# Two transformer layers on one core: V and the maxima's turn exchanged, VectorE's order in slot 6, the second layer's weights, the opening and the end

## The chip, the core and the metric

One core of a Trainium2 chip runs the whole program. Times are microseconds of device time of one execution, from the first instruction to the last. Each run of a kernel gives one time, and the median of the runs counts. One execution was also recorded by the hardware profiler: the profile and the trace come from that one.

## What is computed

Two layers stand one after the other on x of 32 sequences, 256 tokens, 256 channels, in float32. Cut to what matters:

```python
# layer 0, for each sequence b, time_emb = cond_1024[b]
nx = ada_rmsnorm(x, time_emb, w_norm1, ...)        # rms norm, gain and shift from a small network
q, k, v = (nx @ w + b for w, b in (q, k, v))       # 16 heads of 16 channels
q, k = rope(q), rope(k)
probs = softmax(q @ k.T / sqrt(16))
x = x + (probs @ v) @ wo + bo
nx = ada_rmsnorm(x, time_emb, w_norm2, ...)
x = x + (gelu(nx @ w_gate) * (nx @ w_up)) @ w_down # 1024 hidden channels
# layer 1
h = sln(x, w)                                      # layer norm, gain and shift from w
q, k, v = split(h @ Wqkv.T + bqkv)
h1 = (softmax(q @ k.T) / 16 @ v) @ Wp.T + bp + x
out = sln(h1, w) + h1
```

## The kernel before, in words

A job is one sequence in one layer: jobs 0 to 31 are the first layer, jobs 32 to 63 the second. The program is a software pipeline over jobs. Step i works on several jobs at once: scores and V of job i, transposed scores, exponentials and the products with V of job i-1, normalization and output projection of job i-2, the feed-forward part of jobs i-3 and i-4, and projections and norms of jobs i+1 and i+2. Each step has eight slots, one per pair of heads; a slot on TensorE begins with `scores` (line 343) and `scores_t` (line 364). Steps 3 to 34 are `long_step`, from 35 (`SHORT`) on `short_step`; job 0's start, `second_step` (i = 1) and `third_step` (i = 2) are written out one by one.

The order on every engine is written by hand: each of the blocks for TensorE, VectorE, ScalarE, GpSimd and SyncE is a list of calls in its own order, and semaphores join them. An engine that waits holds all that stands behind it in its list; SyncE's list is the queue of DMAs.

Products are made exact to float32 by splitting each operand in a high and a low part (`exact`, three products, lines 289 to 291). So most results are first rounded on ScalarE (`norm_highA`, `qk_higher`, `hid_higher`, `attn_high`) and then subtracted on VectorE (`norm_lowA`, `qk_lower`, `hid_lower`, `attn_low`).

Three PSUM banks are shared by all projections. `take_bank` makes TensorE wait until the last user of a bank is done with it. In long steps bank 0 holds the second q/k projection (`q1`), then V, then a gate and ups 1 and 2; bank 2 holds the turned input (`TA`, read by `affineA` into nfA), then the turned maxima of the step (`mB`, written by `max_turn`, copied by `take_m` into mxT). So V of job i waits for ScalarE's biases of job i's second q/k (`qk_bias`; in layer 1 VectorE's `qk1_lower`), and the turn of the maxima waits for ScalarE's `affineA`. `project_qk(i+1, 1)` in slot 7 takes bank 0 after `gate_up(i-3, 2)`, the product of gate and up 2 on VectorE.

Queries and keys of a job are laid out for the scores in the stack (two in a ring), by 12 DMAs per job from qk_hl: `build_stack(j, 0)` for slots 0 to 3 and `build_stack(j, 1)` for slots 4 to 7. For pairs in `UPPER_BY_ACT` ScalarE issues three of the six. `swap` moves q and k across partitions for the rotation (4 DMAs), `max_rows` brings the turned maxima into the stack for `scores_t`.

The first layer's attention weights lie in wh[0] and wl[0]; the second layer's are loaded over them in three parts during steps 31 and 33 (`load_w1`), rounded by ScalarE (`high_w1`, line 1190) and subtracted by VectorE (`low_w1`, line 912). Step 31 is `i == B - 1`. In the last steps there are no scores any more: step 64 (`i == JOBS`) has only transposed scores and what follows; step 67 (`LAST_ITERATION`) finishes job 63.

## Time and profile before

| | us |
|---|---|
| runs | 1861.80, 1865.75, 1864.84 |
| median | 1864.84 |
| profiled execution | 1861.39 |
| its span | 1859.6 |
| TensorE busy | 1786.1 (96%) |
| VectorE busy | 1395.4 (75%) |
| ScalarE busy | 1325.3 (71%) |
| GpSimd busy | 445.0 (24%) |

The mean granted clock of TensorE is 0.985 of full speed. The page gives busy time by engine, the span in 40 slices, the chain of work that ended last, and the costliest groups of instructions. Starts of products on TensorE overlap: a product's own time is about 0.28 us, but the next starts 0.12 us later. So the starts tell how fast it goes. Where the scores of a slot start tells how long the slot before it took. A bracket at a row's end is the idle time before it, with what ended it.

### The profile page before, as it was taken

Reading aid. Unit: us, or ns where it says so; the run is one execution under the profiler, and the core shown is the slowest. Engines: PE = TensorE matmul, PEld = TensorE weight load, DVE = VectorE, ACT = ScalarE, POOL = GpSimd, SP = SyncE. Lnnn points to the kernel's source line nnn. Section 1 sums busy time; section 2 is a strip of 40 time slices with the busy share of each in tenths; the row PEclk is TensorE's granted clock in tenths of the full one; section 3 lists DMA queues with packets and bytes.
Section 4 is the critical chain, followed back from the end, with each engine's and each line's share of the span. In section 5 each row is a group of like instructions: output and inputs, shape, how many; then the busy total and the mean of one; then the engine's idle time right before and its main releaser. Section 6 shows DMA issues by size and latency. Waiting matters only on the chain.

```text
span 1859.6 us, 45201 instructions
## 1 busy us (share of the span) xinstructions
PE 1786.1 (96%) x17232; PEld 1461.2 (79%) x17232; DVE 1395.4 (75%) x2521; ACT 1325.3 (71%) x2131; POOL 445.0 (24%) x388
## 2 busy tenths in 40 slices
PE   7789999999999999999999998999999999999996
PEld 6568888888888888888888887888777777777774
DVE  5877777777777777777777775666888888888885
ACT  3576777677766777676777675676787888878775
POOL 1313222323232222323222322000111111111113
PEclk8899999999999999999999998999999999999998
DMA  7744535454444444444544453434777777777773
GB/s 174 163 71 81 94 80 88 92 90 84 85 91 88 88 89 88 82 91 87 92 81 86 89 92 84 79 74 79 151 136 152 137 153 141 147 145 148 140 144 72
DMA packets 133446, 196.58 MB, mean 106 GB/s; under 512 B 21553, under 2 KB 57681, under 8 KB 132850
## 3 DMA queue, kind: packets, MB, share of 16 engines
q1 hardware_dynamic: 132018, 192.13, 53.4%
q8 instruction: 140, 2.29, 0.6%
q10 hardware_dynamic: 1216, 1.57, 0.6%
q14 instruction: 72, 0.59, 0.1%
HBM read 49.86 MB, written 25.23 MB: 40 GB/s over the span
## 4 chain that ended last, share of the span: by engine, by line
PE 43%; issue 31%; DMA 10%; SPq 6%; POOL 4%; DVE 3%; ACT 3%; POOLq 0%; ACTq 0%; DVEq 0%
PE d_banks L289 10%; PE d_banks L291 9%; PE d_banks L290 9%; DMA stack<-qk_hl 8%; SPq L1654 5%; PE s_pair L343 5%; PE o_bank L375 5%; PE d_banks L295 4%; PE t_pair L364 2%; DVE mx L739 2%; POOL rstdb L1515 1%; ACT qk_hl L1250 1%; POOL gated L1548 1%; POOL qk_sw L1548 1%; DMA qk_sw<-qk 1%
## 5 line engine op out<-in xcount | busy, mean ns | idle before, releaser
L739 DVE TENSOR_REDUCE mx<-s_pair 128x4 f32<-128x1024 f32 x508 | 621.4, 1223 | 207.3 <-PE s_pair L343 201.9
L1199 ACT ACTIVATE probs<-t_pair 128x1024 f32<-128x1024 f32 x508 | 521.4, 1026 | 247.8 <-PE t_pair L364 241.2
L289 PE MATMUL d_banks<-nbh,wh 128*128 128x256 f32 x1024 | 299.5, 292 | 0.9 <-DVE qk_hl L872 0.7
L290 PE MATMUL d_banks<-nbh,wl 128*128 128x256 f32 x1024 | 288.5, 282 | 0.0
L291 PE MATMUL d_banks<-nbl,wh 128*128 128x256 f32 x1024 | 287.4, 281 | 0.0
L343 PE MATMUL s_pair<-stack 48*128 48x256 f32 x2032 | 257.9, 332 | 28.0 <-DMA stack<-qk_hl 18.5
L375 PE MATMUL o_bank<-probs,val 128*17 128x256 f32 x4096 | 274.2, 386 | 2.7 <-ACT probs L1199 2.7
L343 PEld LDWEIGHTS s_pair<-stack 48*128 48x128 f32 x2032 | 152.9, 186 | 109.2 <-DMA stack<-qk_hl 26.6
L289 PEld LDWEIGHTS d_banks<-nbh,wh 128*128 128x128 f32 x1024 | 193.3, 189 | 33.5 <-issue 29.3
L364 PE MATMUL t_pair<-stack 49*128 49x256 f32 x2032 | 203.9, 279 | 1.9 <-ACT probs L1199 1.7
L290 PEld LDWEIGHTS d_banks<-nbh,wl 128*128 128x128 f32 x1024 | 193.3, 189 | 0.0
L291 PEld LDWEIGHTS d_banks<-nbl,wh 128*128 128x128 f32 x1024 | 193.2, 189 | 0.0
L1537 POOL TENSOR_TENSOR qk_sw<-qk_sw,rope 128x512 f32<-128x512 f32 x63 | 110.0, 1745 | 279.7 <-DMA qk_sw<-qk 279.7
L375 PEld LDWEIGHTS o_bank<-probs,val 128*17 128x17 f32 x4096 | 94.6, 97 | 88.9 <-ACT probs L1199 3.3
L289 PE MATMUL d_banks<-nah,wh 128*128 128x256 f32 x512 | 158.4, 309 | 4.4 <-ACT gated L1278 1.7
L364 PEld LDWEIGHTS t_pair<-stack 49*128 49x128 f32 x2032 | 158.4, 188 | 2.8 <-ACT probs L1199 2.2
L289 PE MATMUL d_banks<-wh,hid_h 128*128 128x256 f32 x512 | 148.3, 290 | 0.0
L291 PE MATMUL d_banks<-nal,wh 128*128 128x256 f32 x512 | 146.4, 286 | 0.0
L290 PE MATMUL d_banks<-nah,wl 128*128 128x256 f32 x512 | 146.0, 285 | 0.0
L290 PE MATMUL d_banks<-wh,hid_l 128*128 128x256 f32 x512 | 144.5, 282 | 0.0
L291 PE MATMUL d_banks<-wl,hid_h 128*128 128x256 f32 x512 | 144.4, 282 | 0.0
L1515 POOL TENSOR_TENSOR rstdb<-msb,mhalf 128x2 f32<-128x2 f32 x64 | 45.1, 704 | 332.8 <-DVE msb L774 189.2
(138 smaller groups left out, 3769.9 us busy)
## 6 DMA issues: line engine op xcount, KB each, us to landing
stack<-qk_hl SPq DMA_DIRECT2D x756, 128.0 KB, 4.7
qk_sw<-qk SPq DMA_DIRECT2D x256, 64.0 KB, 2.0
x_in<-in_x SPq DMA_DIRECT2D x32, 256.0 KB, 3.4
x_res<-in_x SPq DMA_DIRECT2D x32, 256.0 KB, 2.7
mid<-x_rowed SPq DMA_DIRECT2D x32, 256.0 KB, 4.9
mid_n<-x_nrm SPq DMA_DIRECT2D x32, 256.0 KB, 3.4
x_in<-mid_n SPq DMA_DIRECT2D x32, 256.0 KB, 6.4
x_res<-mid SPq DMA_DIRECT2D x32, 256.0 KB, 5.6
```

The lines of the kernel that those rows point to most:

```text
L289: mm(o, ah, bh, start=start and k == 0, stop=False, skip_group_check=True)
L290: mm(o, al, bh, start=False, stop=False, skip_group_check=True)
L291: last = mm(o, ah, bl, start=False, stop=stop and k == len(pairs) - 1, skip_group_check=True)
L295: return mm(o, a, ident[:, :], start=True, stop=True, is_transpose=True)
L343: last = mm(banks[par][:, q * S:(q + 1) * S], stack[p0:p0 + ROWS, r, sl, 0, q * P:(q + 1) * P], stack[p0:p0 + ROWS, r, sl, 1, :], start=Tr ...
L364: last = mm(banks[par][:, k * S:(k + 1) * S], stack[p0:p0 + ROWS + 1, r, sl, 1, k * P:(k + 1) * P], stack[p0:p0 + ROWS + 1, r, sl, 0, :], ...
L375: last = mm(o_bank[32 * h:32 * h + HD + 1, 0:S], val[:, j % VALS, k, 4 * g + h, :], probs[:, g % 2, k, h, :], start=k == 0, stop=k == TT - ...
L739: V.tensor_reduce(mx[:, half, :, s::HALF].rearrange("p q c -> p c q"), pair[:, :, :].rearrange("p c (q k) -> p c q k", q=TT), AX_X, ALU.ma ...
L1199: A(probs[:, g % 2, :, h:h + 2, :].rearrange("p k j q -> p j k q"), pair[:, :, :].rearrange("p c (k q) -> p c k q", k=TT), ACT.Exp, scale= ...
L1515: G.tensor_tensor(rstd[1][:, :], ms[1][:, :], mhalf[:, :], ALU.pow).then_inc(n.rstdB, 1)
L1537: G.tensor_tensor(qk_sw[:, t, :, :], qk_sw[:, t, :, :], rope[:, 1:2, :].broadcast_to([P, 2, S]), ALU.mult).then_inc(n.sins, 1)
L1654: sp.dma_start(*stack_piece(j, t, par, piece)).then_inc(n.stack1 if t else n.stack0, 16)
```

## The change

In the order of the blocks:

- `UPPER_BY_ACT` has one pair more, (2, 1): ScalarE issues the upper half of the second part of stack 2, in slot 0 of `third_step`, and SyncE issues `build_stack(2, 1)` ahead of `swap(3, 1)`.
- TensorE, `third_step`: `turnA(4)` moves from the end of slot 7 to slot 6. VectorE's `scaleA(4)` moves to slot 5, ScalarE's `affineA(4)` to slot 6 ahead of `high_half(2, 1)`, and `attn_high(0)` goes ahead of `high_half(2, 0)`.
- VectorE: in `second_step` `low_half(1, 0)` and `times_cos(2, 0)` change places; before it `qk_lower(1, 1)` and `maxima(0, 7)` go ahead of `sumsA(3)`.
- `long_step`, slot 0: TensorE does `project_v(i)` ahead of `max_turn(i - 1, 1)`, ScalarE `take_v(i)` ahead of `take_m(i - 1, 1)`.
- `long_step`, slot 6, VectorE: `scaleB(i - 2)` and `gate_up(i - 3, 2)` go ahead of `hid_lower(i - 3, 1)`.
- Step 31: `high_w1(0)`, `low_w1(0)` move to slot 2 and `high_w1(1)`, `low_w1(1)` to slot 5, from slots 0, 1 and 2.
- Step 64: scaling of job 60's row, three copies of the outputs and the rounding of job 62's attention move from ScalarE to VectorE. The last sum of job 63 moves from GpSimd to VectorE and is done in two parts, each with a store of its own.

```diff
@@ -36,7 +36,7 @@
 SHARED = 3
-UPPER_BY_ACT = ((0, 0), (0, 1), (1, 0), (2, 0))
+UPPER_BY_ACT = ((0, 0), (0, 1), (1, 0), (2, 0), (2, 1))
@@ -505,10 +505,10 @@
                     if sl == 0:
+                        if on(i):
+                            project_v(i)
...
                             max_turn(i - 1, 1)
-                        if on(i):
-                            project_v(i)
@@ -577,9 +577,10 @@
                         project_out(0)
+                    if sl == 6:
+                        turnA(4)
...
                         turnB(0)
-                        turnA(4)
@@ -830,6 +831,33 @@
 
+            def last_take_o(g):
+                wait(dve, n.pv_made, JOBS - 1, 4, g + 1)
+                if g == 0:
+                    wait(dve, n.o_turned, JOBS - 2, 2, 2)
+                V.tensor_copy(oT[:, g, :], o_bank[:, 0:S]).then_inc(n.o_taken, 1)
+
+            def last_attn_high():
+                j = JOBS - 2
+                o = bank(j, "oT")
+                wait(dve, n.a_turned, j, 1, 1)
+                wait(dve, n.out_made, j - 1, 1, 1)
+                V.tensor_copy(ath[:, :, :], o[:, :].rearrange("p (t n) -> p t n", t=KT)).then_inc(n.a_high, 1)
+
+            def last_scale_row():
+                j = JOBS - 4
+                wait(dve, n.scaledB, j, 2, 2)
+                wait(dve, n.rstdB, j, 1, 1)
+                for tt in range(TT):
+                    V.tensor_scalar(x_ffn[:, tt, :], x_ffn[:, tt, :], rstd[1][:, tt:tt + 1], None, ALU.mult)\
+                     .then_inc(n.scaled_row, 1)
+
+            def last_finish(tt):
+                j = JOBS - 1
+                wait(dve, n.scaled_row, j - B, 2, tt + 1)
+                wait(dve, n.shifted, j - B, 1, 1)
+                V.tensor_tensor(out_of(j)[:, tt, :], out_of(j)[:, tt, :], x_ffn[:, tt, :], ALU.add).then_inc(n.finished, 1)
+
@@ -916,9 +944,9 @@
                     if sl == 0:
+                        low_half(1, 0)
+                    if sl == 1:
                         times_cos(2, 0)
-                    if sl == 1:
-                        low_half(1, 0)
@@ -950,9 +978,9 @@
                         qk_lower(3, 1)
+                        scaleA(4)
...
                         moments(0, 1, n.msB, True)
-                        scaleA(4)
@@ -971,8 +999,6 @@
                             times_cos(i, 1)
-                        if i == B - 1:
-                            low_w1(0)
@@ -990,7 +1016,7 @@
                         if i == B - 1:
-                            low_w1(1)
+                            low_w1(0)
@@ -1017,13 +1043,14 @@
                             qk_lower(i + 1, 0)
+                        if i == B - 1:
+                            low_w1(1)
                     if sl == 6:
-                        if on(i - 3, 0):
-                            hid_lower(i - 3, 1)
...
                             gate_up(i - 3, 2)
+                            hid_lower(i - 3, 1)
@@ -1044,6 +1071,8 @@
                             norm_lowA(i + 1)
+                        if i == JOBS:
+                            last_scale_row()
@@ -1058,6 +1087,8 @@
                             qk1_lower(i + 1, 0)
+                        if i == JOBS:
+                            last_take_o(0)
@@ -1068,13 +1099,23 @@
                             qk1_lower(i + 1, 1)
+                        if i == JOBS:
+                            last_take_o(1)
...
                             moments(i - 3, 1, n.msB, False)
+                        if i == JOBS:
+                            last_attn_high()
...
                             attn_low(i - 2)
-                    if sl == 6 and on(i - 3):
-                        gainB(i - 3)
+                    if sl == 6:
+                        if i == JOBS:
+                            last_take_o(2)
+                        if on(i - 3):
+                            gainB(i - 3)
+                if i == LAST_ITERATION:
+                    for tt in range(TT):
+                        last_finish(tt)
@@ -1139,10 +1180,10 @@
             maxima(0, 6)
+            qk_lower(1, 1)
+            maxima(0, 7)
...
             moments(3, 0, n.msA, True)
-            qk_lower(1, 1)
-            maxima(0, 7)
@@ -1328,20 +1369,21 @@
                         take_m(1, 1)
+                        build_stack_upper(2, 1)
...
                     if sl == 3:
+                        attn_high(0)
                         high_half(2, 0)
-                        attn_high(0)
...
                     if sl == 6:
+                        affineA(4)
...
                         affineB(0)
-                        affineA(4)
@@ -1356,12 +1398,10 @@
                             take_o(i - 2, 3)
+                        if on(i):
+                            take_v(i)
...
                             take_m(i - 1, 1)
-                        if on(i):
-                            take_v(i)
-                        if i == B - 1:
-                            high_w1(0)
@@ -1369,8 +1409,8 @@
                             qk_higher(i, 1)
-                        if i == B - 1:
-                            high_w1(1)
+                    if sl == 2 and i == B - 1:
+                        high_w1(0)
@@ -1394,6 +1434,8 @@
                             qk_higher(i + 1, 0)
+                        if i == B - 1:
+                            high_w1(1)
@@ -1414,7 +1456,7 @@
                         qk1_higher(i + 1, 1)
-                    if sl == 5 and on(i - 2):
+                    if sl == 5 and on(i - 2) and i != JOBS:
@@ -1432,18 +1474,18 @@
                             norm_highA(i + 1)
-                        if on(i - 4, 1):
+                        if on(i - 4, 1) and i != JOBS:
                             scale_row(i - 4)
-                    if sl == 2 and on(i - 1):
+                    if sl == 2 and on(i - 1) and i != JOBS:
...
                             take_m(i, 0)
-                        if on(i - 1):
+                        if on(i - 1) and i != JOBS:
...
                             scaleN(i - 4)
-                    if sl == 6 and on(i - 1):
+                    if sl == 6 and on(i - 1) and i != JOBS:
@@ -1570,7 +1612,7 @@
             def short_step(i):
-                if on(i - 4, 1):
+                if on(i - 4, 1) and i < LAST_ITERATION:
@@ -1666,8 +1708,10 @@
                 else:
-                    wait(sp, n.finished, j - B, 1, 1)
-                    sp.dma_start(tokens(out, j - B), out_of(j)).then_inc(n.out_stored[j % 2], 16)
+                    for tt in range(TT if j == JOBS - 1 else 1):
+                        part = slice(tt, tt + 1) if j == JOBS - 1 else slice(0, TT)
+                        wait(sp, n.finished, j - B, 1, tt + 1)
+                        sp.dma_start(tokens(out, j - B)[:, part, :], out_of(j)[:, part, :]).then_inc(n.out_stored[j % 2], 16)
@@ -1776,8 +1820,8 @@
             swap(3, 0)
+            build_stack(2, 1)
             swap(3, 1)
-            build_stack(2, 1)
@@ -1794,7 +1838,7 @@
             for parity in range(2):
-                sp.wait_ge(n.out_stored[parity], 16 * B // 2)
+                sp.wait_ge(n.out_stored[parity], 16 * (B // 2 + parity))
```

## Rows read from the trace of the kernel before

**Rows 1.** The page, part 1: busy time, share of the span and instructions of each engine

```profile
PE 1786.1 (96%) x17232; PEld 1461.2 (79%) x17232; DVE 1395.4 (75%) x2521; ACT 1325.3 (71%) x2131; POOL 445.0 (24%) x388
```

**Rows 2.** Busy time by stretches: stretch, length, busy of each engine, TensorE's clock, DMA

```profile
89.00:105.70 16.70, 11.29 (x85) 7.56 (x85) 10.76 (x23) 7.51 (x11) 6.45 (x6) 0.70 0.61 139
...
139.60:1131.60 992.00, 979.10 (x9234) 842.40 (x9234) 729.71 (x1423) 708.82 (x1106) 291.50 (x243) 1.00 0.46 87
1131.60:1179.30 47.70, 41.04 (x342) 34.50 (x342) 25.54 (x46) 26.85 (x43) 7.03 (x6) 0.89 0.35 78
```

**Rows 3.** Time line (start, us, instruction), slot 0 of steps 5, 17, 21, 29

```profile
176.13 0.50 PE L343 MATMUL s_pair<-stack 48*128 48x256 f32 x4 [0.27 <-DMA stack<-qk_hl]
...
177.96 0.27 PE L295 MATMUL d_banks<-ident,mx 128*16 128x128 f32 x1
...
617.30 0.50 PE L343 MATMUL s_pair<-stack 48*128 48x256 f32 x4 [0.23 <-DMA stack<-qk_hl]
...
618.00 1.03 ACT L1215 ACTIVATE nfA<-d_banks,mod 128x256 f32<-128x256 f32 x2
...
619.18 0.27 PE L295 MATMUL d_banks<-ident,mx 128*16 128x128 f32 x1
...
622.34 0.50 PE L343 MATMUL s_pair<-stack 48*128 48x256 f32 x4
...
764.65 0.50 PE L343 MATMUL s_pair<-stack 48*128 48x256 f32 x4 [0.88 <-DMA stack<-qk_hl]
...
766.31 0.28 PE L295 MATMUL d_banks<-ident,mx 128*16 128x128 f32 x1
...
769.38 0.50 PE L343 MATMUL s_pair<-stack 48*128 48x256 f32 x4
...
1058.07 0.50 PE L343 MATMUL s_pair<-stack 48*128 48x256 f32 x4 [0.25 <-DMA stack<-qk_hl]
...
1059.92 0.27 PE L295 MATMUL d_banks<-ident,mx 128*16 128x128 f32 x1
```

**Rows 4.** Chain that ended last, in order of time, end of step 17

```profile
648.74 5.19 DMA stack<-qk_hl
...
653.98 0.52 PE s_pair L343 x4
```

**Rows 5.** Time line of TensorE, slot 1 of step 17: eight turns of the outputs

```profile
625.97 1.04 PE L295 MATMUL d_banks<-ident,oT 128*128 128x128 f32 x8
```

**Rows 6.** Time line of SyncE's queue, slot 0 of step 17: rows of the maxima

```profile
621.80 1.16 SPq L1660 DMA_DIRECT2D stack<-mxT  x2
```

**Rows 7.** Time line, step 17: VectorE's slot 6 and TensorE's projection in slot 7

```profile
648.27 0.69 DVE L893 TENSOR_TENSOR hid_l<-gated,hid_h 128x512 fp32r<-128x512 f32 x1 [0.41 <-ACT hid_h L1285]
...
649.40 1.28 DVE L888 TENSOR_TENSOR gated<-gated,d_banks 128x512 f32<-128x512 f32 x2
...
650.23 0.36 PE L289 MATMUL d_banks<-nah,wh 128*128 128x256 f32 x1
```

**Rows 8.** Time line of TensorE, slot 0 of step 32, which begins at 1179.33

```profile
1181.29 0.27 PE L295 MATMUL d_banks<-ident,mx 128*16 128x128 f32 x1 [0.24 <-ACT nfA L1215]
```

**Rows 9.** Time line of ScalarE, step 31: rounding of the second layer's weights

```profile
1139.97 1.06 ACT L1190 ACTIVATE wh<-w 128x1024 fp32r<-128x1024 f32 x1 [4.10 <-DMA w<-in_w_all]
...
1152.40 0.63 ACT L1190 ACTIVATE wh<-w 128x512 fp32r<-128x512 f32 x1 [9.42 <-DMA w<-in_w_all]
```

**Rows 10.** Time line, step 2: SyncE's queue and TensorE

```profile
80.42 3.86 SPq L1654 DMA_DIRECT2D stack<-qk_hl  x6
...
89.02 0.80 PE L343 MATMUL s_pair<-stack 48*128 48x256 f32 x4 [3.04 <-DMA stack<-qk_hl]
...
102.37 1.11 PE L295 MATMUL d_banks<-ident,xn 128*128 128x128 f32 x4 [2.25 <-DVE xn L792]
...
104.69 1.09 PE L295 MATMUL d_banks<-ident,x_in 128*128 128x128 f32 x4 [1.20 <-ACT nfB L1229]
```

**Rows 11.** Time line of GpSimd, the last sum

```profile
1855.77 1.26 POOL L1554 TENSOR_TENSOR gated<-gated,x_ffn 128x512 f32<-128x512 f32 x1 [1.08 <-ACT x_ffn L1300]
```

## The prediction

> **What bounds the kernel now.** The page's first part comes first: TensorE is busy for 96% of the span [rows 1], so an edit gains only where TensorE waits, where its clock is at the lower level, or where it does less. Next, the view of busy time by stretches, cut where the scores of a slot begin on TensorE, says where that is [rows 2]. The 27 steps 4 to 30 take 992.0 us, 36.74 each, with 979.1 busy and the clock at full speed: little to take per step, but 27 times. Step 31 takes 47.7 us, 11 more than its neighbours, at a mean clock of 0.89. The last stretch of step 2 takes 16.7 us with 11.3 busy, at 0.70.
>
> Then one step by the time line of each engine [rows 3]. The turn of the maxima (the 16-column product from mx) in slot 0 starts 1.88 us after the scores where step 17 begins (617.30 to 619.18). After step 21's late start, when ScalarE was ahead, it starts 1.66 us after them (764.65 to 766.31). So about 0.2 us is a wait, though the view names none. What ends it is ScalarE's normalized rows (nfA), 618.00 to 619.03, whose bank the turn takes over. I read this for every step: the first is step 5 (1.83), the last step 29 (1.85), and in steps 5 to 30 only 12, 21 and 30 start it at 1.66. From scores to scores slot 0 lasts 5.04 us in step 17 and 4.73 in step 21 [rows 3]; over steps 5 to 30 the excess above 4.73 adds up to 6.6 us.
>
> The second wait is at a step's end. The chain runs from slot 5 over ScalarE's rounding and six DMA issues of SyncE to a transfer of 5.19 us, whose landing releases the next scores [rows 4]; the scores wait 0.23 to 0.27 us for it in a typical step [rows 3]. Its length is set from slot 5 on, so a gain ahead of slot 5 is kept, but one in slots 6 and 7 only lengthens this wait.
>
> **The change part by part.**
>
> *Slot 0, V ahead of the turn (steps 3 to 34).* V's bank is freed by ScalarE's biases, which end before nfA starts, so V waits for neither. The 6.6 us go. But the turn now stands between two groups of 256-column products instead of behind the 17-column ones. There it was nearly free: clear steps need nothing extra for it. Between full products it takes its own slot; the nearest row is a group of eight turns in 1.04 us, 0.13 each, with 0.11 between starts inside a group [rows 5]. The bounds are 0 and 0.13; I take 0.11, as the row has the same neighbours. Net over steps 4 to 30: 6.6 - 27 x 0.11 = 3.6 us (3.1 to 6.6).
> The Trainium skill (TensorE: Matmul & The Clock Gate, Back-to-back issue gap) gives about 81 ns for a 128-column product in a stream with its weight loads. By that the turns would cost 2.2 us and the net would be 4.4; the trace has 0.11 to 0.13, which is used.
> The turned maxima reach ScalarE 1.1 us later, as it copies V first. SyncE issues their two rows at 621.80 now [rows 6], 4.5 us into the step, kept there by the DMAs ahead. The copy will end about 4.1 us into it (V's product 1.45 us, the turn, V's copy 0.6, the turn's 0.25). So SyncE's queue, with six stack DMAs behind, hardly moves: 0 to 0.3 us, hidden, since those six wait for a later rounding.
>
> *Slot 6, scaling and product ahead of the subtraction.* VectorE now waits for hid_h (0.41), does the subtraction at 648.27, and only at 649.40 the two products of 1.28 us [rows 7]. The first ends at about 650.05. TensorE's next projection takes over that bank and starts at 650.23 [rows 7], some 0.27 us later than behind a similar group of turns. Moved up, the scaling starts at about 647.8 and the product is out by 649.1, a microsecond earlier. ScalarE's tail of the step moves up by up to 1 us too, which would by itself remove the wait of slot 0: the two edits aim at one wait and do not add. The 0.27 us in slot 7 lie in the shadow of the transfer, so in steps 4 to 30 I cost them at nothing; if that cover were thinner they would be worth up to 27 x 0.27 = 7 us. The postponed subtraction ends near 649.8; its reader, the down projection in slot 7, starts near 651.7, so it costs nothing. In steps 31 to 34 no rope stands in front and the transfer is early. There 0.27 is real in slot 7 of 31 to 33, and slot 0 of 32 to 34 lasts 5.2 us (turn at 1181.29, 1.96 into the step, a wait named this time [rows 8]); at 4.73 + 0.11 that is 0.37 x 3. VectorE's subtraction for the second projection, which V then waits for, moves up with ScalarE. Together 1.1 + 0.5 (32, 33) = 1.6 us (0.3 to 2.2).
>
> *The second layer's weights (step 31).* ScalarE's two copies stand idle for 4.10 and 9.42 us for their loads [rows 9], VectorE's maxima queue behind, TensorE stops and its clock falls. Copies and subtractions now come in slots 2 and 5, at about +11.8 and +27.6 us of the step. The loads go out at +3.3 and about +12.6, and took about 5 us each, so both have landed. The work stays: 1.06 + 0.63 on ScalarE, about as much on VectorE. It falls into idle time (VectorE has over 2 us behind its sums in slot 2); if all of it stood on the path it would cost 3.6. The first layer-two projection needs the bank of the second gelu, now about 1 us later, within 0.1 of when it is wanted. The step becomes like step 32 after the change, 36.7 - 0.37 - 0.27 = 36.1: 47.7 - 36.1 = 11.6 us (8.0 to 11.8), clock included.
>
> *Opening.* SyncE issues the second half of stack 2 at 80.42 for 3.86 us, behind eight swap DMAs, and scores of slot 4 wait 3.04 us for it until 89.02 [rows 10]. It moves ahead of four swaps, and three of the six go over ScalarE. What it needs (the last turned scores of job 0) is there at about 77.3, so SyncE's three are out by 79.2. ScalarE's start at 81.0 and hold it for 1.9 us, at SyncE's 0.64 an issue; the next exponential slips from 81.4 to 83.0, which moves TensorE to 86.7 for slot 4, where it was ready at about 86.0. With a landing of 4.2 to 5.3 us behind 82.95 the scores start at 87.2 to 88.3: 0.8 to 1.8 us. Behind this wait the clock is at its lower level (mean 0.70 from here to the step's end [rows 2]); if the shorter wait keeps it up, the 5.9 us of slot 4 become 3.3, so 0 to 2.5, and I take 1.2.
> The Trainium skill (DMA: Bandwidth & Descriptors, Issuing engines are not separate DMA queues) holds that a second issuing engine saves only the time of issuing. By that ScalarE's share is worth 3 x 0.64 = 1.9 us of issue less its own 1.6 of delay, next to nothing, and the gain is that of the order.
> The turn for job 4 moves from behind job 0's (104.69, after waits of 2.25 and 1.20 [rows 10]) to slot 6, where TensorE is idle. Slot 7 then has one turn and no second wait: 105.7 - 103.4 = 2.3, less 0.3 as VectorE's scaling for it delays the last maximum: 2.0 (1.5 to 2.4). The remaining swaps on VectorE in step 1 exchange waits of like size, and turn_attn's early copy only keeps the output projection on time: -0.3 to 0.3. Less time at the lower clock in step 3: 0 to 1.3, taken as 0.4. Sum 4.9 us (2.0 to 7.5).
>
> *End.* At i = 64 five passes leave ScalarE, but TensorE's written order (the turn of the outputs between the third and fourth scores) holds each next exponential; 0.1 us. In the last iteration GpSimd's sum takes 1.26 us from 1855.77, and the store goes out right behind it [rows 11]. In two parts on VectorE the first runs beside ScalarE's second scaling, and the second part (half of a 128x512 product, which took 0.64 [rows 7]) ends near 1856.2: 0.8. Together 0.9 (0.3 to 1.5; a second store's issue, 0.34, is the loss counted).
>
> **Sum**: 3.6 + 1.6 + 11.6 + 4.9 + 0.9 = 22.6 us. The profiled execution took 1861.4 us (span 1859.6), so 1838.8. It is 3.4 us under the median of the runs, 1864.84, and next to the fastest; from the median it is 1842.2. I forecast 1841.0.
>
> **The rivals.**
> (a) *More comes through* (0.18). The turn hides behind V, the transfer lands earlier as its chain moves up, or the opening keeps full clock. For it: where the transfer was early (step 24's slot 7 lasted 4.90, not 5.15) the step got shorter. Against it: the chain from slot 5 is 13.5 us in nearly all steps. Worth 3 to 10 us: 1831 to 1838.
> (b) *Only the weights and little else* (0.22). The net of slot 0 is eaten by the turn and by the transfer, and ScalarE's issues give back the opening's gain. For it: one wait has two cures, and a transfer waits behind each step. 11.6 + 0.9 + 2 to 5: 1845 to 1850.
> (c) *The wait only moves* (0.05). In step 31 copies stand ahead of the gelus and TensorE's banks wait for them, or V finds its bank taken: the weights bring 6, the rest 2 to 4: 1853 to 1857.
> (d) *Slower* (0.03). The later turn holds SyncE's queue, and six stack DMAs behind it land after slot 4's scores. They are issued from about 8.7 us into the step, so this decides from a turned copy later than about 7.5, against 4.1 expected; each step would then lose what it is later by, and with 1 us in 30 steps the 30 us outweigh the rest: 1872. The present issue at 4.5 [rows 6] speaks against it.
>
> **How the numbers follow.** The forecast, 1838 to 1845, has 0.52. The range of 8 in 10 leaves the top of (b), (c), (d) and the bottom of (a) out: 1833 to 1849. About 0.2% (3.7 us) is what a measurement of this kernel tells from no change: faster 0.95, same 0.02, slower 0.03.
>
> **What would show it.** Steps 5 to 30: V 1.7 us after the scores, the turn about 3.2, slot 0 near 4.84, the step near 36.5, and a wait for the stack transfer grown to about 0.5. If slot 7 falls under 5.0 us, (a) holds. Step 31: 36 us at full clock, no wait of the weight copies. Scores of slot 4 in step 2 near 88, step 3's start near 101. Last store about 0.8 us closer to the end of the projection. I would be wrong if the named chain from slot 5 were longer or shorter than 13.5 us, or if the step stayed at 36.7.

## The result, and the profile after

The changed kernel takes 1845.44 us (median of five runs, 1843.49 to 1846.65) where the kernel before takes 1864.54 (five runs, 1858.05 to 1865.75): a ratio of 0.990, interval 0.988 to 0.992, 19 us faster. The forecast was 1841.0 with a range of 1833 to 1849. The profiled execution of after has a span of 1842.4 us, 17.2 less than before's 1859.6, and this table tells where they lie; the forecast's sum was 22.6.

| stretch | before | after | moved | forecast |
|---|---|---|---|---|
| start of step 4 (opening) | 139.60 | 140.64 | +1.0 | -4.9 |
| steps 4 to 30 | 992.0 | 987.8 | -4.2 | -3.6 |
| step 31 | 47.70 | 36.25 | -11.5 | -11.6 |
| steps 32 to 34 | 109.6 | 108.4 | -1.2 | -1.6 |
| steps 35 to 62 | 522.1 | 522.3 | +0.2 | 0 |
| job 63 to the end | 48.5 | 47.0 | -1.5 | -0.9 |

One term missed, the opening. Busy time by stretches of after (stretch, length, busy of PE, PEld, DVE, ACT, POOL, TensorE's clock, DMA share, GB/s), to be read beside [rows 2]:

```profile
92.96:106.32 13.36, 9.27 (x86) 5.92 (x87) 11.04 (x25) 7.67 (x12) 5.47 (x5) 0.87 0.65 124
140.64:1128.40 987.76, 970.10 (x9235) 841.71 (x9235) 720.32 (x1423) 716.64 (x1108) 290.85 (x242) 1.00 0.45 88
1128.40:1164.65 36.25, 36.08 (x344) 31.22 (x344) 25.81 (x46) 26.64 (x42) 7.05 (x6) 1.00 0.48 103
```

Step 31 has full clock and no idle time to speak of. In steps 4 to 30 TensorE still stands for 17.7 us. Here is slot 0 of step 18 in the time line of after (the spot of [rows 3]):

```profile
652.13 1.03 ACT L1256 ACTIVATE nfA<-d_banks,mod 128x256 f32<-128x256 f32 x2
652.58 0.51 PE L343 MATMUL s_pair<-stack 48*128 48x256 f32 x4 [0.63 <-DMA stack<-qk_hl]
...
655.76 0.27 PE L295 MATMUL d_banks<-ident,mx 128*16 128x128 f32 x1
...
656.73 1.15 SPq L1702 DMA_DIRECT2D stack<-mxT  x2
...
657.39 0.50 PE L343 MATMUL s_pair<-stack 48*128 48x256 f32 x4
```

nfA now begins ahead of the scores, not 0.7 us behind them; the turn stands 3.18 us into the step and waits for nothing; the slot lasts 4.81 us. The scores wait 0.63 us for the transfer where they waited 0.23; the middle value of the 27 steps is 0.57, and 0.25 before. The waits that end on TensorE in steps 4 to 30 (engine and line, releaser: us in total, times, longest) say the same of all 27 steps, first before, then after:

```profile
PE s_pair L343 <- DMA stack<-qk_hl: 8.4, 25, 1.0
PE d_banks L295 <- ACT nfA L1215: 0.6, 2, 0.4
```

```profile
PE s_pair L343 <- DMA stack<-qk_hl: 18.2, 28, 1.3
```

So 10 us of what the edits gave ahead of the transfer went into the wait for it. The chain that ended last shows why, at the end of step 17 of after, beside [rows 4]:

```profile
643.22 0.63 ACT qk_hl L1291
643.91 0.66 SPq L1696
...
647.21 5.32 DMA stack<-qk_hl
652.58 0.51 PE s_pair L343 x4
```

VectorE in slot 6 of step 17 of after (beside [rows 7]): scaling, product, subtraction, product, without a wait. The second product ends at 648.64, 1.33 us behind the scores of slot 7; before it ended 1.83 behind them (650.68 and 648.85).

```profile
646.24 0.61 DVE L793 TENSOR_SCALAR xn<-x_mids,rstdb 128x256 f32<-128x256 f32 x2
646.76 0.68 DVE L916 TENSOR_TENSOR gated<-gated,d_banks 128x512 f32<-128x512 f32 x1
647.36 0.69 DVE L921 TENSOR_TENSOR hid_l<-gated,hid_h 128x512 fp32r<-128x512 f32 x1
647.96 0.68 DVE L916 TENSOR_TENSOR gated<-gated,d_banks 128x512 f32<-128x512 f32 x1
```

ScalarE's copies of the weights in step 31 of after (beside [rows 9]) have no wait named any more:

```profile
1139.88 1.05 ACT L1231 ACTIVATE wh<-w 128x1024 fp32r<-128x1024 f32 x1
...
1156.02 0.62 ACT L1231 ACTIVATE wh<-w 128x512 fp32r<-128x512 f32 x1
```

The opening is where a step of the forecast failed. In after's profile step 1 begins 1.2 us later and takes 2.4 us more, step 2 takes 2.9 less and step 3 0.4 more. TensorE in step 1, time line, before and then after:

```profile
59.44 0.28 PE L295 MATMUL d_banks<-ident,mx 128*16 128x128 f32 x1
60.94 1.07 PE L295 MATMUL d_banks<-ident,x_in 128*128 128x128 f32 x4 [1.23 <-ACT mxT L1265]
61.95 0.80 PE L343 MATMUL s_pair<-stack 48*128 48x256 f32 x4
```

```profile
61.06 0.38 PE L295 MATMUL d_banks<-ident,mx 128*16 128x128 f32 x1
63.57 1.11 PE L295 MATMUL d_banks<-ident,x_in 128*128 128x128 f32 x4 [2.13 <-DVE x_in L787]
64.70 0.80 PE L343 MATMUL s_pair<-stack 48*128 48x256 f32 x4
```

The turn for job 3 follows the turn of the maxima by 1.50 us in before and by 2.51 in after, and waits for another engine: for VectorE's scaling, which sits behind the sums that now come behind the last maximum (time line of VectorE, and of GpSimd, in after):

```profile
59.67 0.74 DVE L748 BATCH_NORM_STATS2 st6a<-x_in 128x6 f32<-128x256 f32 x2
...
61.84 1.26 POOL L1579 TENSOR_TENSOR qk_sw<-qk_sw,rope 128x512 f32<-128x512 f32 x1
61.91 1.61 DVE L787 TENSOR_SCALAR x_in<-x_in,rstda 128x256 f32<-128x256 f32 x2 [0.81 <-POOL rstda L1550]
```

The scaling itself is slower too: 1.61 us for the two halves, against 0.61 in before. It starts 0.07 us behind GpSimd's product for the rotation and its first half ends just behind that product's end. At 0.61 it would have ended at 62.52, and the turn would have stood hardly later than in before.

### The profile page after: what moved, and what is told of

The parts are those of the page before. It is cut to its first block, busy times and chain, and to the rows that moved or that the text cites. A ratio compares the mean times of both kernels' runs of the same rounds, so it can differ in the third digit from the quotient of the medians.

```text
span 1842.4 us, 45205 instructions
## 1 busy us (share of the span) xinstructions
PE 1774.2 (96%) x17232; PEld 1458.5 (79%) x17232; DVE 1390.9 (75%) x2529; ACT 1330.1 (72%) x2125; POOL 442.2 (24%) x387
## 4 chain that ended last, share of the span: by engine, by line
PE 46%; issue 31%; DMA 9%; SPq 5%; POOL 4%; DVE 3%; ACT 2%; ACTq 0%; POOLq 0%; DVEq 0%
PE d_banks L289 11%; PE d_banks L290 9%; PE d_banks L291 9%; DMA stack<-qk_hl 8%; PE o_bank L375 6%; PE s_pair L343 5%; SPq L1696 5%; PE d_banks L295 3%; PE t_pair L364 3%; DVE mx L740 1%; POOL rstdb L1557 1%; ACT qk_hl L1291 1%; POOL qk_sw L1590 1%; POOL gated L1590 1%; DMA x_in<-mid_n 0%
```

## The experiments

The first four make one part of the change alone on the kernel before; their reference is 1865.13 us (23 runs beside them).

**Slot 0 alone** (V and its copy ahead of the turn and its copy):

```diff
+project_v(i)
 max_turn(i - 1, 1)
-project_v(i)
```

> The kernel before with slot 0 alone changed: V ahead of the turn on TensorE, its copy ahead of the turn's on ScalarE. Theory: the turn's wait goes, the turn costs about 0.08 us behind V, so slot 0 lasts 4.81 us in all of steps 4 to 30 and slot 7 stays at 5.15 with its wait of 0.25 for the stack transfer. In steps 32 to 34 V runs into VectorE's subtraction of the second projection and slot 0 stays at 5.1 to 5.2. About 4.5 us faster than before. Rival: SyncE's queue is held by the later copy, stack DMAs land late, slot 4's scores wait: steps of 36.7 or more, no gain or a loss.

Measured: 1861.42 us, ratio 0.9981 (0.9970 to 0.9991). Steps 4 to 30 take 989.2 us against 992.0, slot 0 4.82; steps 32 to 34 keep their 5.21 us in slot 0, where V now waits 0.23 us for VectorE. The order by itself brings some 3 us, and nothing in layer two. Slot 0 gives 4.3 us in steps 4 to 30; 1.4 of them come back as a longer wait for the stack transfers (9.8 us in all, against 8.4).

**Slot 6 alone:**

```diff
-hid_lower(i - 3, 1)
 scaleB(i - 2)
 gate_up(i - 3, 2)
+hid_lower(i - 3, 1)
 gate_up(i - 3, 3)
```

> The kernel before with VectorE's slot 6 alone changed. Theory: ScalarE's tail moves up by about 0.9 us, so the turn no longer waits for nfA though it still stands ahead of V: slot 0 lasts 4.73 us. The 0.27 us of the projection's wait in slot 7 turn into a longer wait for the stack transfer, slot 7 stays at 5.15. Steps of 36.4, 32 to 34 about 0.5 shorter each: 7 to 8 us faster than before, more than by slot 0's exchange. Rival: ScalarE's tail is bound elsewhere, slot 0 stays at 5.0 and the change in slot 0 alone did it: no gain.

Measured: 1855.3 us, ratio 0.9944 (0.9931 to 0.9956). The time line of its step 18:

```profile
649.29 1.04 ACT L1214 ACTIVATE nfA<-d_banks,mod 128x256 f32<-128x256 f32 x2
649.60 0.50 PE L343 MATMUL s_pair<-stack 48*128 48x256 f32 x4 [0.49 <-DMA stack<-qk_hl]
...
651.26 0.28 PE L295 MATMUL d_banks<-ident,mx 128*16 128x128 f32 x1
...
654.33 0.50 PE L343 MATMUL s_pair<-stack 48*128 48x256 f32 x4
```

nfA begins 0.3 us before the scores, the turn in its old place stands at 1.66 us, the slot takes 4.73. Steps 4 to 30 take 985.4 us: 6.6 less than before, to the tenth the excess that the forecast had summed up. This edit alone removes the whole wait, and in 32 to 34 as well (slot 0 4.72). The wait for the transfers grows to 17.3 us in all. So the two edits cure one wait, and this is the better cure.

**The weights alone** (copies and subtractions in slots 2 and 5 of step 31):

```diff
+                    if sl == 2 and i == B - 1:
+                        high_w1(0)
...
                             qk_higher(i + 1, 0)
+                        if i == B - 1:
+                            high_w1(1)
```

> The kernel before with the second layer's weights alone moved (slots 2 and 5 of step 31). Theory: step 31 takes 36.7 us instead of 47.7 at full clock, nothing else changes: 11 us faster. Rival: the copies ahead of the gelus hold TensorE's banks in slot 3 and 5, step 31 takes 38 to 42 us: 6 to 9 us faster.

Measured: 1852.17 us, ratio 0.9931 (0.9917 to 0.9945). Step 31 by stretches:

```profile
1136.70:1173.43 36.73, 36.44 (x342) 31.28 (x342) 26.31 (x46) 26.73 (x43) 6.88 (x6) 1.00 0.50 102
```

11.0 us less than 47.70, clock at full speed. Of the other 0.5 us down to after's 36.25, 0.2 are slot 0's (4.99 to 4.81) and 0.3 slot 7's (4.84 to 4.53). In this kernel, with the weights moved and VectorE's slot 6 as before, the projection in slot 7 of step 31 comes 0.68 us behind the turns; in after it is 0.41 (1160.78 and 1161.19):

```profile
1169.29 0.66 PE L295 MATMUL d_banks<-ident,xn 128*128 128x128 f32 x4
1169.97 0.36 PE L289 MATMUL d_banks<-nah,wh 128*128 128x256 f32 x1
```

**The opening alone** (all hunks of the steps before step 3):

```diff
-UPPER_BY_ACT = ((0, 0), (0, 1), (1, 0), (2, 0))
+UPPER_BY_ACT = ((0, 0), (0, 1), (1, 0), (2, 0), (2, 1))
+build_stack(2, 1)
 swap(3, 1)
-build_stack(2, 1)
...
```

> The kernel before with the whole opening of the change and nothing else. Theory: the sums for job 3 behind the last maxima make VectorE's scaling late, the turn for job 3 holds TensorE until about 63.5 and its clock stays low for longer: step 2 begins 2 to 3.5 us later, the second half of stack 2 and job 4's turn win about as much, step 4 begins within 1 us of 139.6: no difference. Rival: the late turn was chance of the clock in one profiled run, and the opening wins 3 to 5 us.

Measured: 1863.06 us, ratio 0.9989 (0.9975 to 1.0003): not to be told from nothing. In its profile the turn for job 3 is not late, although the swaps are in: it follows the turn of the maxima by 1.50 us (60.11 and 58.61). VectorE's scaling takes 0.62 us there (59.30), as GpSimd's product starts only behind it, at 60.49. Step 2 begins 0.8 us later than in before, where 2 to 3.5 were expected. So the time came out as expected, but not for the reason expected.

The next four start from the changed kernel and share one reference, before at 1865.8 us (11 runs).

**The changed kernel again:**

> The changed kernel itself once more, as the reference for the three kernels beside it. Both theories expect the ratio of the first comparison, 0.990, about 1845.5 us, and the step of 36.50 us.

Measured: 1843.9 us, ratio 0.987 (0.984 to 0.990); step 36.50.

**Without slot 0's order** (the first diff, reversed):

```diff
-project_v(i)
 max_turn(i - 1, 1)
+project_v(i)
```

> The changed kernel with slot 0 in its old order again (the maxima's turn ahead of V, on TensorE and ScalarE), all else kept. Theory (one wait, two cures, and slot 6 is the better one): slot 0 falls from 4.81 to 4.73 us and the step from 36.50 to 36.41, since the turn hides behind the 17-column products and nothing waits for nfA any more; 27 x 0.09 + 3 x 0.09 = 2.7 us less than the changed kernel, 1842 to 1843.5 us. Rival (the edits add, so that V ahead is worth something of its own): slot 0 returns to about 5.0, and the kernel is 3 to 5 us slower than the changed one.

Measured: 1842.4 us, ratio 0.9864 (0.9834 to 0.9895). Slot 0 is 4.73, the step 36.41, steps 4 to 30 take 984.7 us where the two profiles of the changed kernel have 987.8 and 988.0. The traces bear the theory out; 1.5 us between the medians are less than such runs resolve. V ahead of the turn costs 0.08 to 0.09 us a step once slot 6 is in order.

**Without VectorE's swaps in steps 0 and 1:**

```diff
 maxima(0, 6)
+sumsA(3)
+moments(3, 0, n.msA, True)
 qk_lower(1, 1)
 maxima(0, 7)
-sumsA(3)
-moments(3, 0, n.msA, True)
```

> The changed kernel without VectorE's two swaps in steps 0 and 1 (the sums and moments for job 3 stand again between the last two maxima of job 0; multiplication by the cosine ahead of the splitting of the weights). Theory (the late scaling for job 3 moved the turn in step 1 from 60.94 to 63.57 us and ate the opening's gain): the turn in step 1 is back near 61 us, scores of slot 1 near 62, and step 4 starts 2 to 5 us earlier than the changed kernel's 140.64, so the kernel is 2 to 5 us faster, 1840.5 to 1843.5. Rival (the swaps cost nothing, the opening is set by where the clock falls): step 4 starts at 140 to 141 and the time is that of the changed kernel within 1 us.

Measured: 1844.32 us, ratio 0.9878 (0.9849 to 0.9907), no faster than the changed kernel. In its profile the turn is back where the theory had it:

```profile
60.58 1.08 PE L295 MATMUL d_banks<-ident,x_in 128*128 128x128 f32 x4 [1.22 <-ACT mxT L1306]
61.59 0.79 PE L343 MATMUL s_pair<-stack 48*128 48x256 f32 x4
```

and step 3 starts at 101.2 and step 4 at 135.4. But this profile is the fastest of its six runs, with a mean clock of 0.991 where the other five have 0.986 or 0.987. That the swaps make the turn late in the changed kernel is shown; its price in the median is not.

**The rounding ahead of the gelus.** This edit isn't in the change. It shortens the chain that the forecast said sets each step's end:

```diff
+qk_higher(i + 1, 0)
 gelu(i - 3, 2)
 gelu(i - 3, 3)
-qk_higher(i + 1, 0)
```

> The changed kernel with one more edit in slot 5 of the first layer's steps: ScalarE rounds the rotated q and k of the next job (0.62 us) ahead of the two gelus and of the table load before them (1.28 us) instead of behind. Theory (the chain from slot 5 over this rounding, six issues and a transfer of about 5.2 us sets the end of each step, and a gain behind slot 5 only lengthens the wait for it): the rounding starts near 677.3 instead of 679.8 in the step of the 652.58 start, the first issue moves up by as much, the wait of 0.63 us for the transfer goes, slot 7 falls from 5.18 to about 4.55 and the step from 36.50 to 35.9: 27 x 0.6 = 16 us less, about 1829 us. Rival 1 (something else stands right behind the transfer, as the projection's bank or the maxima): the step keeps 36.2 to 36.5 and the gain is under 8 us. Rival 2 (the gelus, 0.6 us later, hold TensorE's banks): slots 5 and 6 grow by 0.3 to 0.6 and eat it.

Measured: 1828.05 us, ratio 0.9788 (0.9757 to 0.9819), 16 us less than the changed kernel. ScalarE and SyncE's queue in slot 5 of step 18 of this kernel, time line:

```profile
669.81 0.63 ACT L1291 ACTIVATE qk_hl<-qk 128x512 fp32r<-128x512 f32 x1 [0.33 <-POOL qk L1583]
670.46 1.28 ACT L1319 ACT_TABLE_LOAD   x1
671.75 1.08 ACT L1319 ACTIVATE gated<-d_banks 128x512 f32<-128x512 f32 x2
```

```profile
670.52 3.91 SPq L1696 DMA_DIRECT2D stack<-qk_hl  x6
```

The step began at 644.77, so the issues start 25.75 us into it, against 27.92 in after (680.50 in a step that began at 652.58). Waits on TensorE and busy time in steps 4 to 30:

```profile
PE s_pair L343 <- DMA stack<-qk_hl: 0.2, 1, 0.2
```

```profile
141.22:1112.81 971.59, 970.71 (x9236) 842.41 (x9236) 729.34 (x1423) 707.98 (x1107) 292.49 (x243) 1.00 0.46 89
```

The 18.2 us of waiting are gone, slot 7 takes 4.53 us (5.18) and the step 35.85 (36.50) in most steps, and TensorE is busy for 970.7 of 971.6 us. The first rival doesn't hold: nothing stood close behind the transfer. The second holds in four of the 27 steps (8, 17, 22, 26), where slots 6 and 7 take 9.9 us together instead of 9.23, about 3 us in all. There the rounding waits over 2 us for GpSimd's sum, and the gelus stand behind it. Step 17, which begins at 608.13:

```profile
635.03 0.63 ACT L1291 ACTIVATE qk_hl<-qk 128x512 fp32r<-128x512 f32 x1 [2.17 <-POOL qk L1583]
635.68 1.28 ACT L1319 ACT_TABLE_LOAD   x1
```

The last four share one reference, 1865.54 us (23 runs).

**The end alone:**

```diff
-wait(sp, n.finished, j - B, 1, 1)
-sp.dma_start(tokens(out, j - B), out_of(j))
+for tt in range(TT if j == JOBS - 1 else 1):
+    wait(sp, n.finished, j - B, 1, tt + 1)
...
```

> On the kernel before, the end alone: the last sum on VectorE in two parts and the last store in two, and at iteration 64 the passes that leave ScalarE. Theory: the end from job 63's start shrinks from 48.51 to about 47.0 us as in the changed kernel's trace, 1.0 to 1.6 us in all, so 1864 against 1865.5. Rival (the 47.0 of the changed kernel came from somewhere else, since a run with slot 0 alone had 46.80): the end stays within what it varies by from run to run, and the last store comes 0.8 us or less earlier behind the last product.

Measured: 1865.16 us, ratio 1.0001 (0.9985 to 1.0018), so at most some 3 us. From job 63 to the end the profiles with the old end have 46.8 to 48.5 us (six executions, mean 47.7), those with the new one 45.6 to 47.0 (eight, mean 45.9).

**The opening without VectorE's swaps** (the opening alone, less these):

```diff
+sumsA(3)
+moments(3, 0, n.msA, True)
 qk_lower(1, 1)
 maxima(0, 7)
-sumsA(3)
-moments(3, 0, n.msA, True)
...
-low_half(1, 0)
+times_cos(2, 0)
```

> On the kernel before, the opening's stack and turn alone (the second half of stack 2 partly over ScalarE and ahead of four swaps; the turn for job 4 in slot 6 of step 2), without VectorE's swaps in steps 0 and 1. Theory of the forecast: step 2 gets 3 to 4.9 us shorter and step 4 starts at 134.7 to 136.6; the kernel takes 1860 to 1862 where the kernel before takes 1865. Rival (what step 2 gives, the clock takes back in steps 1 and 3, whatever VectorE's order): step 2 is 3 us shorter in the profile, but the median moves by 2 us or less, as with the swaps (0.9989).

Measured: 1862.93 us, ratio 0.9993 (0.9977 to 1.0008). One of its twelve runs took 5143.58 us, for a reason that no trace shows; the ratio leaves it out. In its profile step 2 takes 24.5 us, but step 4 starts at 140.4: the rival's case, and the interval includes a ratio of 1.

**The rounding in the changed kernel, again:**

> The changed kernel with ScalarE's rounding ahead of the gelus in slot 5 once more, as the reference for the combination beside it. Both theories: about 1828 us, the step 35.85, slot 0 at 4.81, slot 7 at 4.53.

Measured: 1831.49 us (four runs, 1826.12 to 1836.12), ratio 0.9824 (0.9799 to 0.9849); the step is 35.85.

**The parts that proved themselves, with the early rounding** (against the changed kernel: also slot 0 in the old order, on ScalarE too, and no swaps in steps 0 and 1):

```diff
+qk_higher(i + 1, 0)
 gelu(i - 3, 2)
 gelu(i - 3, 3)
-qk_higher(i + 1, 0)
...
+max_turn(i - 1, 1)
 project_v(i)
-max_turn(i - 1, 1)
```

> The parts that proved themselves, with the early rounding in slot 5: slot 6 on VectorE, the weights, the stack and turn of the opening, the end, and the rounding ahead of the gelus; slot 0 and VectorE's two swaps in steps 0 and 1 as in the kernel before. Theory: slot 0 at 4.73, slot 7 at 4.53, the step 35.77 (35.85 less 0.08), so 27 x 0.08 + 3 x 0.09 = 2.4 us less than with slot 0 as in the changed kernel: 1825 to 1826.5, a ratio of about 0.978 to before. Rival (with the transfer's cover gone, slot 0 in its old order waits again for something that the transfer had hidden): slot 0 at 4.9 or more, and no faster than 1828.

Measured: 1824.32 us (four runs, 1823.48 to 1828.24), ratio 0.9791 (0.9769 to 0.9812): the fastest kernel of the study, ahead of before and after. But its rival came true in part. Slot 0 takes 4.71 to 4.81 us in 19 of the 27 steps and 5.05 to 5.29 in eight; the mean over steps 5 to 30 is 4.87, above the 4.81 of V first. Step 9 of it, which starts at 314.01:

```profile
314.01 0.50 PE L343 MATMUL s_pair<-stack 48*128 48x256 f32 x4
...
314.85 1.06 ACT L1256 ACTIVATE nfA<-d_banks,mod 128x256 f32<-128x256 f32 x2
...
316.05 0.27 PE L295 MATMUL d_banks<-ident,mx 128*16 128x128 f32 x1 [0.31 <-ACT nfA L1256]
```

With the transfer's wait gone TensorE reaches the next step 0.6 us earlier, and nfA can be late for the old order again. Six of the eight steps follow one in which the rounding waited 1.7 us or more for GpSimd, which sets ScalarE back; there are no more such waits in this profile. Its steps 4 to 30 take 972.3 us, V first 971.6 and 970.7. So V ahead of the turn, a small loss in the changed kernel, is worth a little once the chain is short. V first together with the old order of steps 0 and 1 wasn't tried.

## Why the prediction came out as it did

*What bounds the kernel, and the chain.* Right, and shown from both sides. The wait for the transfers is 8.4 us before, 9.8 with slot 0 alone, 17.3 with slot 6 alone and 18.2 with both: what slot 6 gave behind the chain's start went into it. And moving the chain's rounding up, by 2.2 us in step 18, ended that wait. The forecast's 0.5 us for the grown wait is 0.57 in the middle of the 27 steps.

*Slot 0.* Forecast 3.6 us over steps 4 to 30 as 6.6 less 27 x 0.11. Measured 4.2 in the profile. The 6.6 are exact (slot 6 alone); the turn behind V costs 0.08 to 0.09 (4.81 against 4.73), not 0.11, some 2.3 us in all. The row of eight turns [rows 5] was the wrong gauge by 0.02 to 0.03 us.
The Trainium skill (TensorE: Matmul & The Clock Gate, Back-to-back issue gap) has about 81 ns for such a product in a stream with its weight loads; the 0.08 to 0.09 us measured here agree with it, where the forecast preferred the row.
The maxima's rows are issued at 656.73, 4.15 us into the step, where the forecast had its copy ending at 4.1; SyncE's queue was not held.

*Slot 6.* Costed at nothing on top in steps 4 to 30, and on top of slot 0 it gave 989.2 - 987.8 = 1.4 us. The forecast said that this edit would remove slot 0's wait by itself and that the two do not add, but didn't draw the consequence: V ahead of the turn is then a loss. That the wait of 0.27 us in slot 7 lies in the transfer's shadow is right: TensorE's projection comes 0.41 us behind the turns in step 17 (647.98 and 648.39), and the step keeps its end.

*Steps 31 to 34.* Forecast 1.6 us in 32 to 34, measured 1.2, all of it slot 0 (5.21 to 4.81, three times). The term of 0.27 us in slot 7 was carried over from step 17 without a row of those steps. In 32 and 33 it isn't there: slot 7 lasts 4.57 and 4.53 us in both kernels. In step 31 before has none either, as its time line shows, but there the weights' waits stand ahead of it; with the weights moved it appears, 0.3 us.

```profile
1175.46 0.66 PE L295 MATMUL d_banks<-ident,xn 128*128 128x128 f32 x4
1175.87 0.36 PE L289 MATMUL d_banks<-nah,wh 128*128 128x256 f32 x1
```

*Step 31.* Forecast 11.6, measured 11.5, for the reason given: 11.0 are the weights', 0.3 slot 7's and 0.2 slot 0's, where the forecast's 36.1 had taken off 0.27 and 0.37.

*The opening.* Forecast 4.9 us (2.0 to 7.5; the upper ends of its terms add up to 8.3); the profile has a loss of 1.0. Step 2 did get shorter. From the scores of slot 3 to the step's end it takes 16.5 us, against 21.1 in three of the five profiles with the old opening and 18.9 and 19.9 in the other two; the first half's wait, the clock and the turn had been put at 4.0 to 5.0. (Slot 4 gives 1.1 of it, 4.8 us for 5.9, but two profiles with the old opening have 4.8 there too, so that part is the clock's and not the edit's.) Slots 0 to 2 take 6.9 us instead of 6.3 where the granted clock is 1.00 in them, and 7.8 to 8.0 where its mean is 0.78 or 0.79, as in one profile with the old opening (7.8). The forecast had counted 0.7 us there for ScalarE's issues, and still the scores of slot 4 to come 0.8 to 1.8 us earlier; in the changed kernel without the swaps they come 10.06 us into the step, against 10.65 in before, 0.6 earlier. No run separates ScalarE's share of the issues from the new order in SyncE's queue.

The step that failed is "the remaining swaps on VectorE in step 1 exchange waits of like size". In five of the six profiles with the swaps VectorE's scaling for job 3 starts 0.05 to 0.07 us behind GpSimd's product and takes 1.6 us instead of 0.6; slot 0 of step 1 then lasts 4.0 to 4.8 us, against 3.1 to 3.7 in the nine others. The same slowing (1.26 and 1.51 us) stands in two profiles without the swaps, but there the scaling begins ahead of the step's first scores. Over the profiles of this study step 1 takes 21.2 to 22.4 us with the swaps (six executions, mean 21.8) and 19.4 to 21.3 without (eight, mean 20.0). The profile of the opening alone, with the swaps but without that meeting, has 21.2, and the opening without them 21.3, at a lower mean clock in step 1 (0.70 against 0.76). So how much of the difference is the swaps' and how much the clock's stays open. Step 4 starts at 134.8 to 140.4 with the opening changed but without the swaps (three), at 137.7 to 141.2 with them (six), and at 139.4 to 144.1 in the old opening (five). So before's profile, at 139.6, was among the early ones, and a single profile misstates the opening by a few us. What the opening gives in the median stays open: both runs that try it alone have intervals that include a ratio of 1.

*The end.* Forecast 0.9, measured 1.5 in the profile; from VectorE's last x_mids (1851.60 before, 1835.49 after) to the end of the span it is 8.0 us and then 6.9, 1.1 for the split where 0.8 were expected. The medians can't resolve it.

*The sum.* The profile's 17.2 us are 5.4 short of 22.6; the opening is 5.9 of it. Medians gave 19.1 against 23.8, so the time fell 0.4 us beyond the likeliest case, at the lower edge of (b), inside the range. Of (b)'s mechanism half came true: the opening's gain was given back, though in step 1 rather than by ScalarE's issues alone, while steps 4 to 34 kept their net. That the other terms came out within 0.6 us each, in one profile of each kernel, is in part luck: repeats of one kernel differ by some 2 us at the start of step 4 and by 1.2 at the end.

## What to carry to other kernels

When two edits aim at one wait, run each alone: here the cheaper one did the whole job and the other only added its cost. When a wait that ends each step grows by what the edits ahead of it save, follow its chain back to where it starts and move that: 0.6 us of ScalarE's work ahead of a 1.28 us table load and two gelus was worth nearly as much as the whole change. And gauge a wait by a row of the step it is claimed for, since the same code waits in one layer and not in the next, and may begin to wait once another edit has taken a longer stop away.

## What the runs showed that was not expected

*A late transfer drags the clock with it, in steps that no edit touched.* Steps 35 to 62 take 521 to 528 us in thirteen of the profiles and 534.3 in one, that of the second run of the early rounding. From the start of its step 43, by stretches:

```profile
1409.16:1425.19 16.03, 16.03 (x176) 11.52 (x175) 14.23 (x23) 12.52 (x22) 3.21 (x3) 1.00 0.93 149
1425.19:1430.82 5.63, 2.36 (x21) 2.02 (x21) 1.54 (x2) 2.45 (x4) 0.00 (x0) 0.92 0.85 133
1430.82:1441.69 10.87, 10.87 (x77) 7.30 (x77) 6.31 (x9) 5.24 (x9) 2.50 (x2) 0.57 0.34 65
```

The DMA engines are at 0.93, the scores at 1430.82 come 3.27 us late, and behind them the granted clock is at its lower level for some 10 us. That makes step 43 21.7 us and step 44 22.3 where 18.3 is usual. Steps of this part with a mean clock under 0.95 stand in three of the fourteen profiles. Slower runs of one kernel go with a lower clock: of the twelve runs of the end alone, the six fastest have mean clocks of 0.983 to 0.989 and the six slowest 0.981 to 0.983. Whether such dips or the opening make that difference isn't shown.

*An order that was nearly free.* With the rounding, 0.62 us, moved ahead of the table load, the gelus begin 27.0 us into the step instead of 26.0 and the exponential behind them 0.2 us later, and still the six issues start up to 2.2 us earlier. The price is that the block now stands where the rounding stands. It waits for GpSimd in each of these steps, from 0.3 to 2.3 us, and where that is over 2 us slots 6 and 7 grow by 0.6 to 0.7 us.

*VectorE's scaling was slower beside GpSimd.* The same two passes took 0.61 us in before and 1.61 in after, where a product of GpSimd ran at the same time. Over the fourteen profiles they take 0.60 to 0.62 us where the two did not overlap and 1.26 to 1.62 where they did (seven). An edit that moves work on one engine can so lengthen it by what it then meets on another.
